# Edge layer 3 reordered with loaded comparison matrices, edge layer 1 interleaved, small maps on two row groups

**Profiler page.** One profiled execution on the slowest core, in us unless ns is written; L12 is line 12 of the kernel. 1 busy time (PEld: TensorE's weight loads), 2 busy tenths in 40 slices (PEclk: granted clock), 3 DMA queues, 4 the chain that ended last, 5 costly groups with the idle time before them and its releaser, 6 DMA issues. The chain is left out here.

```text
span 6852.4 us, 142378 instructions
## 1 busy us (share of the span) xinstructions
PE 5176.7 (76%) x33666; PEld 4717.2 (69%) x33666; DVE 5024.0 (73%) x17401; ACT 3619.9 (53%) x9222; POOL 4012.2 (59%) x4009
## 2 busy tenths in 40 slices
PE   3445999744458887998999566648888888886777
PEld 3334888644447776998777465548888888886777
DVE  2114888689976764776777599968888888886787
ACT  0001555478854445998555389953444444443555
POOL 5765555477756665776666466644444445442776
PEclk6556999955579998999999889977888888887777
DMA  7775555488855554887555489953333333332676
GB/s 134 117 111 132 157 157 158 118 226 234 232 163 150 149 148 131 231 229 201 156 155 160 113 249 268 262 161 76 78 78 78 78 78 78 78 78 61 183 195 183
DMA packets 835187, 1031.91 MB, mean 151 GB/s; under 512 B 239251, under 2 KB 544036, under 8 KB 834990
## 3 DMA queue, kind: packets, MB, share of 16 engines
q1 hardware_dynamic: 637454, 700.88, 36.2%
q0 software_dynamic: 183552, 298.16, 19.7%
q10 hardware_dynamic: 14112, 32.12, 1.6%
HBM read 632.17 MB, written 398.48 MB: 150 GB/s over the span
## 5 line engine op out<-in xcount | busy, mean ns | idle before, releaser
L475 POOL DMA_INDIRECT n_s_rows<-sums,n_s_idx x1568 | 1588.6, 1013 | 670.4 <-issue 444.7
L380 POOL DMA_INDIRECT l_e_g<-table_a,l_e_gidx x1176 | 1165.9, 991 | 1233.3 <-DVE l_rows L1985 601.5
L1893 ACT ACTIVATE l_turned<-l_turn_ps 128x384 f32<-128x384 f32 x784 | 365.3, 489 | 820.8 <-PE l_turn_ps L1793 813.7
L410 ACT ACTIVATE l_e_out<-l_e_sums 128x192 f32<-128x192 f32 (+3 forms) x1568 | 478.5, 311 | 413.3 <-PE l_e_sums L848 148.1
L1793 PE MATMUL l_turn_ps<-ident,l_msg 128*128 128x128 f32 x2352 | 436.7, 317 | 208.8 <-DVE l_msg L2009 202.7
L665 PE MATMUL l_m_ps<-l_w,l_turned 128*128 128x96 f32 (+2 forms) x3920 | 543.6, 270 | 2.7 <-ACT l_turned L713 1.8
L665 PEld LDWEIGHTS l_m_ps<-l_w,l_turned 128*128 128x128 f32 x3920 | 526.3, 192 | 18.0 <-ACT l_turned L713 16.5
L713 ACT ACTIVATE l_turned<-l_turn_ps 128x384 f32<-128x384 f32 (+1 forms) x784 | 335.1, 437 | 371.6 <-PE l_turn_ps L658 366.1
L380 POOL DMA_INDIRECT l_e_g<-table_x,l_e_gidx x392 | 395.0, 1008 | 230.0 <-DMA l_e_gidx<-in_edge_index 123.3
L380 POOL DMA_INDIRECT l_e_g<-table_c,l_e_gidx x392 | 433.0, 1105 | 131.2 <-issue 131.2
L1793 PEld LDWEIGHTS l_turn_ps<-ident,l_msg 128*128 128x128 f32 x2352 | 339.5, 178 | 218.7 <-issue 202.6
(11 more groups left out here) (280 smaller groups left out, 16707.1 us busy)
## 6 DMA issues: line engine op xcount, KB each, us to landing
l_e_drow<-in_dst_rows SPq DMA_DIRECT2D x392, 257.0 KB, 3.8
table_x<-n_x SPq DMA_DIRECT2D x196, 320.0 KB, 4.2
n_x<-table_x SPq DMA_DIRECT2D x196, 320.0 KB, 3.6
table_a<-n_f SPq DMA_DIRECT2D x196, 320.0 KB
sums<-l_e_out SPq DMA_DIRECT2D x98, 384.0 KB
sums<-l_e_out SPq DMA_DIRECT2D x98, 328.0 KB
sums<-l_e_out SPq DMA_DIRECT2D x98, 324.0 KB
table_a<-p_h ACTq DMA_DIRECT2D x98, 320.0 KB
```

Source lines behind the costliest of these rows:

```text
L380: pool.indirect_dma_start(out=self.rows_in[k][p][:, j, 0:D], out_offset=None, in_=table, in_offset=bass.IndirectOffsetOnAxis(ap=self.gathe ...
L410: act.activation(self.out[p][:, j, 0:self.width], self.o_ps[k % 2][:, 0:self.width], ACT.Copy).then_inc(self.sig["out_ready"], 1)
L475: pool.indirect_dma_start(out=self.rows[p][:, j, :], out_offset=None, in_=self.sums, in_offset=bass.IndirectOffsetOnAxis(ap=self.idx[p][:, ...
L1893: act.activation(turned[k % 2][:, :], turn_ps[k % 2][:, 0:3 * P], ACT.Copy).then_inc(sig["turn_taken"], 1)
```

**Timings so far.**

- time, median of 3 runs: 6823.76 us (6815.6 to 6824.22)
- the profiled execution's own time: 6854.22 us
- its span: 6852.4 us
- TensorE / VectorE / ScalarE / GpSimd busy: 76% / 73% / 53% / 59%
- granted clock, mean: 0.822
- 5000 to 5500 us (layer 3 edges): TensorE / VectorE / ScalarE / GpSimd busy: 431.6 / 424.7 / 205.7 / 242.4 us
- 3250 to 3900 us (layer 2 edges): granted clock: 0.96
- 1990 to 2610 us (layer 1 edges): granted clock: 1.00

**Task.**

```python
msg_s = (s_n @ Ws_src)[src] + (s_n @ Ws_dst)[dst]
msg_v = einsum(v_n, Wv_src)[src] + einsum(v_n, Wv_dst)[dst]
w1 = rbf @ W_rbf
m1_s, m1_v = _cg_tp(msg_s, msg_v, y0, y1, *split(w1))         # products, dots, crosses
a = leaky(m1_s @ W_alpha); a = sum(a * alpha_dot)             # logits, 4 heads
ex = exp(a - segment_max(a, dst)[dst]); alpha = ex / segment_sum(ex, dst)[dst]
val_s = m1_s @ Ws_val; val_v = einsum(m1_v, Wv_val) * sigmoid(val_s @ Wg)
m2_s, m2_v = _cg_tp(sigmoid(val_s), val_v, y0, y1, *w2)       # second product
h = concatenate([m2_s @ Ws_vlin, einsum(m2_v, Wv_vlin)])
agg = segment_sum(alpha * h, dst)
```

**Patch.**

- Layer 3's edge pass no longer computes `sel`. Layer 0 stores each `sel` to memory (256 KB a step) and layer 3 loads it, in the place of the row of destinations; it has four buffers of `sel`.
- Layer 3's stages stand in another order on TensorE, ScalarE and VectorE. The small weight map of a step is issued among the maps of logits and values, which now wait for `tail_taken`; `tail_ps` moves to the bank of the sums. `ve`, `c1`, `c2` and `dot` have one copy for each product. Work of the second product (its scaling by `e0`, in nine smaller ScalarE instructions) moves from VectorE to ScalarE. Three multiplications of `weighted` become one, for which ScalarE writes a wider exponential.
- Layer 1's maps of one step and sums of the step before are interleaved, tile by tile, as in layers 0 and 2.
- Layers 0, 1 and 2 have four row buffers for the gather instead of two.
- The small maps of layers 1 and 3 (`radial`, `weights`) use 64 of the rows for each of two halves of the step, as in layers 0 and 2.

```diff
 # EdgeCommon
+    def load_sel(self, sp, t, p4):
+        reach(sp, self.sig["summed"], SUB * t - 3 * SUB)
+        sp.dma_start(self.sel[p4]..., self.pr.sels[bass.ds(t * P, P), :]).then_inc(self.sig[f"sel_loaded{p4}"], 16)
+    def store_sel(self, act, t, p):
+        reach(act, self.sig["sel_made"], t + 1)
+        act.dma_start(self.pr.sels[bass.ds(t * P, P), :], self.sel[p]...).then_inc(self.sig[f"sel_stored{p}"], 16)
     def gather(self, pool, t, p4):
-        reach_gate(pool, sig[self.rows_read], t - 1, sig["pool_gate"])
+        reach_gate(pool, sig[self.rows_read], t - self.deep + 1, sig["pool_gate"])
...
 # edges_layer1, TensorE
-                for j in range(SUB):
-                    mm = pe.matmul(rad_ps[:, j, 0:D], feat[p][:, j * P:(j + 1) * P], w[:, cr:cr + D],
+                for j in (0, 2, 1, 3):
+                    c, rows = j % 2 * P, slice(j // 2 * NS, j // 2 * NS + NS)
+                    mm = pe.matmul(rad_ps[:, j, 0:D], feat[p][rows, c:c + P], w[rows, cr:cr + D], start=True, stop=True)
...
+            def map_and_sum(t, p):
+                maps, summing = present(t, T), present(t - 1, T)
+                if maps:
+                    reach(pe, sig["products"], t + 1)
+                    turn(t, p, 0)
                 reach(pe, sig["scaled"], t)
+                reach(pe, sig["sel_made"], t)
                 for k in range(SUB):
-                    if k + 1 < SUB:
+                    if maps and k + 1 < SUB:
                         turn(t, p, k + 1)
+                    if summing:
+                        sums(t - 1, 1 - p, k)
+                    if maps:
+                        linear(t, p, k)
-            rolled(pe, T, [(map_step, 1), (sum_step, 2), (radial, 0)])
+            rolled(pe, T, [(map_and_sum, 1, 1), (radial, 0)])
...
 # edges_layer3, TensorE
+                    if k == 2 and present(t, T):
+                        weights(t, p)
...
-            rolled(pe, T, [(turn_top, 4), (lambda t, p: heads_and_sums(t, p, (0, 1)), 4, 1), (turn_logits, 3),
-                           (lambda t, p: heads_and_sums(t, p, (2, 3)), 4, 1), (logits_values, 2), (weights, 1)])
+            rolled(pe, T, [(lambda t, p: turn_top(t, p % 2), 4), (lambda t, p: heads_and_sums(t, p, (0, 1, 2)), 4, 1),
+                           (lambda t, p: turn_logits(t, p % 2), 3), (lambda t, p: heads_and_sums(t, p, (3,)), 4, 1),
+                           (lambda t, p: logits_and_weights(t, p % 2), 1, 1)], 4)
 # edges_layer3, ScalarE
+            def second_and_sums(t, p):
+                u, q = t - 1, 1 - p
+                for k in range(-1, SUB):
+                    if present(u, T) and k + 1 < SUB:
+                        take(k + 1, tiles_before_second(u, T))
+                    if present(t - 2, T) and k >= 0:
+                        ec.take_out(act, t - 2, p, k)
+                    if k == 0 and present(t, T):
+                        open_gates(t, p)
+                    if k == 1 and present(u, T):
+                        exponentials(u, q)
+            def scalars_of_second(t, p):
...
+                act.activation(scalars(msg2[p]), half_tanh[:, :, 0:NS], ACT.Identity, bias=half_col[:, 0:1], scale=0.5)
+                for j in range(SUB):
+                    col = half_e0[:, bass.ds(t * SUB + j, 1)]
+                    act.activation(msg2[p][:, j, 0:NS], half_tanh[:, j, 0:NS], ACT.Identity, bias=col, scale=col)
+            def vectors_of_second(t, p):
+                reach(act, sig["values"], t + 1)
+                for j in range(SUB):
+                    ins = act.activation(scaled(msg2[p])[:, j, :, :], opened[:, j, :, :], ACT.Copy,
+                                         scale=pr.edge4[:, bass.ds(t * (SUB * 6) + 6 * j, 1)])
+                ins.then_inc(sig["second_scaled"], 1)
+            def first_and_second(t, p):
+                u, q = t - 1, 1 - p
+                for k in range(SUB):
+                    if present(t, T):
+                        take(k, tiles_before_first(t))
+                    if k == 0 and present(u, T):
+                        scalars_of_second(u, q)
+                    if k == 2 and present(u, T):
+                        vectors_of_second(u, q)
...
-            rolled(act, T, [(take_second, 4, 1), (exponentials, 4), (take_sides, 4), (take_first, 2), (gate, 2)])
+            rolled(act, T, [(second_and_sums, 3, 2), (take_sides, 4), (first_and_second, 2, 1), (take_values, 2)])
 # edges_layer3, VectorE
             def make_second(t, p):
-                dve.tensor_tensor(scaled(m), v, e_of(t, 0, 1).to_broadcast([P, SUB, 3, NV]), ALU.mult)
-                dve.tensor_tensor(m[:, :, 0:NS], scalars(m), e_0(t, NS), ALU.mult)
...
             def weigh(t, p):
-                for i in range(3):
-                    ins = dve.tensor_tensor(by_head(weighted[p][:, :, NS + NV * i:NS + NV * (i + 1)]), by_head(e_h[:, :, i, :]),
-                                            e.to_broadcast([P, SUB, HEADS, 8]), ALU.mult)
+                dve.tensor_tensor(weighted[p][:, :, NS:D]..., e_h[:, :, :, :], ex_of_vectors[...], ALU.mult)
...
-            rolled(dve, T, [(make_logits, 3), (subtract_top, 4), (open_values, 3), (maxima, 3), (make_second, 3),
-                            (lambda t, p: ec.make_sel(dve, t, p), 4), (weigh, 4), (make_first, 1)])
+            rolled(dve, T, [(open_rows, 1), (make_logits, 3), (subtract_top, 4), (open_values, 3), (weigh, 4), (maxima, 3), (make_second, 3),
+                            (make_first, 1)])
```

More of the change, by code:

```diff
@@ L337, with __init__ @@
 class EdgeCommon:
-    def __init__(self, pr, ctx, sig, tables, sums, rows_read, row_width=D, banks=2):
+    def __init__(self, pr, ctx, sig, tables, sums, rows_read, row_width=D, banks=2, sel_from_memory=False, deep=2):
         nc = pr.nc
-        self.pr, self.sig, self.tables, self.rows_read = pr, sig, tables, rows_read
+        self.pr, self.sig, self.tables, self.rows_read, self.deep = pr, sig, tables, rows_read, deep
         self.sums, self.width = sums
         width = self.width
-        for n in ("gathered0", "gathered1", "joined"):
+        for n in [f"gathered{p}" for p in range(deep)] + ["joined"]:
             sig[n] = pr.lasting.enter_context(nc.semaphore(f"{pr.name}_{n}"))
@@ L351, in __init__ @@
         self.gather_idx = [sb(f"e_gidx{p}", [P, 3 * SUB], I32) for p in range(4)]
-        self.rows_in = [[sb(f"e_g{k}_{p}", [P, SUB, row_width]) for p in range(2)] for k in range(len(tables))]
-        self.drow = [sb(f"e_drow{p}", [P, STEP + 2], I32) for p in range(2)]
-        self.sel = [sb(f"e_sel{p}", [P, SUB, P]) for p in range(2)]
+        self.rows_in = [[sb(f"e_g{k}_{p}", [P, SUB, row_width]) for p in range(deep)] for k in range(len(tables))]
+        if not sel_from_memory:
+            self.drow = [sb(f"e_drow{p}", [P, STEP + 2], I32) for p in range(2)]
+        self.sel = [sb(f"e_sel{p}", [P, SUB, P]) for p in range(4 if sel_from_memory else 2)]
         self.out = [sb(f"e_out{p}", [P, SUB, width]) for p in range(2)]
@@ L392, in store, with make_sel @@
             self.sig[f"stored{p}"], 16)
-    def make_sel(self, dve, t, p):
+    def make_sel(self, dve, t, p, kept=False):
         sig, pr = self.sig, self.pr
+        if kept:
+            reach(dve, sig[f"sel_stored{p}"], dma_count(t - 2, p, 16))
         reach(dve, sig[f"dst_loaded{p}"], dma_count(t, p, 16))
@@ L577, in edges_conv @@
         width = v_col + 3 * NV
-        ec = EdgeCommon(pr, ctx, sig, [(pr.table_a, 0)], into, "messages", D + 2 * NV, banks=1)
+        ec = EdgeCommon(pr, ctx, sig, [(pr.table_a, 0)], into, "messages", D + 2 * NV * cross, banks=1, deep=4)
         tp = TensorProduct(pr, ctx, sig, cross, "tp")
@@ L731, in _ @@
             act.wait_ge(sig["constants_set"], 8)
-            rolled(act, T, [(silu, 0)] + [(copies, 1)] * cross + [(take_both, 2, 1), (take_scalars, 2)])
+            rolled(act, T, [(lambda t, p: silu(t, p % 2), 0)] + [(copies, 1)] * cross
+                   + [(lambda t, p: take_both(t, p % 2), 2, 1), (lambda t, p: take_scalars(t, p % 2), 2)]
+                   + [(lambda t, p: ec.store_sel(act, t, p % 2), 3)] * keep_sel, 4)
+            if keep_sel:
+                for p in range(2):
+                    act.wait_ge(sig[f"sel_stored{p}"], 16 * (T // 2))
             ec.take_rest(act, m_ps)
@@ L747, in messages @@
                 reach(dve, sig["weights"], t + 1)
-                tp.emit(dve, t, p, ec.rows_in[0][p], w_ps, "messages")
+                tp.emit(dve, t, p % 2, ec.rows_in[0][p], w_ps, "messages")
             def combine(t, p):
-                ec.make_sel(dve, t, p)
+                ec.make_sel(dve, t, p, keep_sel)
                 reach(dve, sig["scalars_taken"], t + 1)
@@ L761, in combine @@
                                   ALU.add).then_inc(sig["combined"], 1)
-            rolled(dve, T, [(messages, 1), (combine, 2)])
+            rolled(dve, T, [(messages, 1), (lambda t, p: combine(t, p % 2), 2)], 4)
     finish_pass(nc, sig)
@@ L776, in edges_layer1 @@
```

(125 more changed lines are left out.)

98 lines of the change are left out of this document (48 added, 50 removed).

**Estimate beforehand.** The prediction took VectorE to bound layer 3's step once TensorE's waits shrink and its clock stays high. Its terms: 6824 - 300 (layer 3) + 10 (layer 1) - 15 (layer 2) + 5 (layer 0), about 6525 us, 8 in 10 between 6430 and 6660.

**Effect.** The kernel now needs 6.3% less time.

The changed kernel takes 6393.02 us (median of 4 runs, 6391.57 to 6400.02), against 6823.99 us before on the same chip: a ratio of 0.9365 (95% interval 0.9348 to 0.9383), 431 us less. The forecast was 6525 us with a range down to 6430, so the direction was right and the size too small by about a third.

A forecast was written before the change was run, and what follows sets the result against it.

The forecast's parts named there:

- What bounds layer 3: Layer 3's edge pass before: no engine full; TensorE waits for VectorE's first messages, clock falls to 0.56, heads take 9.1 us.
- The work that is left: Layer 3, per step: VectorE loses 1.7 us, leaving 12.8, about 13.3 with small gaps; TensorE under 12 us at full clock.
- The step of 14.0 us: Layer 3's edge pass: 14.0 us expected a step, ScalarE's new work delaying some maps; 300 us less over 98 steps.
- Layer 1, +10 us: Layer 1: small map saves 0.4 us, but sums no longer fill the time in which VectorE scales; about +10 us.
- Layers 2 and 0: Layer 2: four buffers spare waits for rows, about 15 us less; layer 0: stores beside a busy TensorE, +5 us.
- The way to the other side: Layer 3: ScalarE's fixed order holds TensorE back, step 17.4 us, layer 1 slower; about 6880 us; chance of slower 0.05.

**Why the prediction was right about the direction and wrong about the size.**

**The main cause.** The gain of 431 us comes mostly from layer 3's edge pass, 354 of the 461 us by which the two profiled spans differ: a step takes 13.3 us and not 16.9. TensorE no longer stands still once a step for the last of VectorE's messages (2.0 us a step before, 0.2 us after for the same wait), its granted clock there is 1.00 and not 0.82, and VectorE, 96% busy, sets the step. The runs split it, per step of layer 3:

| new order of layer 3 with | weight map last | weight map amid the maps |
|---|---|---|
| VectorE's old work | 15.33 us (6607 us in all) | 15.09 us (6591 us) |
| VectorE's reduced work | 16.16 us (6710 us) | 13.26 us (6393 us) |

The rest of the change there (the order of the stages, the tails in another bank, second copies, the shorter weight map) is worth 1.6 us a step, its parts not separated. The place of the weight map and the reduced work are worth 2.1 us together and nothing sure apart: the place alone moves the time less than the runs' intervals, and the reduced work alone costs 100 us. In the kernel before and in each of the five runs that changed layer 3, TensorE has one pause of 1.6 to 2.2 us a step, and a mean clock of 0.75 to 0.88. Only with both parts does the pause vanish; in the step read, the last message then comes 0.2 us after TensorE's last map. That the pause brings the clock down is read from these traces side by side: no run sets the pause or the clock alone.

**What bounds layer 3: right.** The prediction read from one step that TensorE waits, the clock falls and the heads take 9.1 us, so that no engine is full. It holds: with VectorE's work as it was and the weight map still last, the rest of the new order alone took the step from 16.9 to 15.33 us, and VectorE's busy time stayed at 14.4 us a step. So its work did not set the 16.9 us. The kernel before with nothing changed but the comparisons loaded decides nothing: one execution took 6758 us and three 6873 to 6907, against 6837.

**The work that is left: right.** The prediction gave VectorE 12.8 us of work and a floor of 13.3 a step, and TensorE under 12 us at full clock. Measured were 12.8 us busy (482.1 of 500 us) and a step of 13.26, and 11.6 us for TensorE.

**The step of 14.0 us: mis-sized.** The step that failed is the 0.7 us that the prediction added to the floor for maps delayed by ScalarE's new work. Nothing of it showed: the step took 13.26 us. The forecast also started from 17.1 us a step where the gathers give 16.9, which hid 20 us of the miss; 300 us less were forecast for layer 3 and 354 measured. ScalarE did get 9.3 us of work a step (9.5 forecast) and did delay maps: TensorE waits 43.9 us in 500 for its takes, not 9.1. But with the weight map in front of the second half, VectorE never waited for it, and TensorE was idle for 1.7 us of a 13.3 us step: the delays fell into time that it had to spare.

**Layer 1, +10 us: wrong in sign, -62 us, and the larger miss (72 us, against 54 in layer 3).** The step that failed is the weighing of the interleaving. The forecast gave the small map 0.4 us a step and let the interleaving lose more than that, as the sums no longer fill the time in which VectorE scales. The small map did save 0.4 us (0.81 us and not 1.25), and TensorE does wait now while VectorE scales:

```profile
PE l_pT_ps L857 <- DVE l_msg L951: 67.7, 70, 1.2
```

That is 1.0 us a step. But it waits for nothing else in the same 400 us, where before it waited 0.7 us a step for ScalarE, and its busy time fell from 5.6 to 4.8 us a step. With layer 1's maps and sums one after the other again the kernel took 6435 us and layer 1 587.9 us, so the interleaving gained 31 us where a loss was forecast. The other 31 us fall to row groups and buffers together, by subtraction.

Layer 1 after, timeline of TensorE around its pause:

```profile
2300.19 0.81 PE L850 MATMUL l_rad_ps<-l_w,l_feat 64*128 64x160 f32 x8
...
2302.43 0.44 PE L857 MATMUL l_pT_ps<-ident,l_prod 128*128 128x128 f32 x2 [1.05 <-DVE l_msg L951]
```

On the small map, the Trainium skill ("TensorE: Matmul & The Clock Gate", "Why this matters for your kernels") says that matmuls with few rows run concurrently when each lies in a row group of its own. The trace agrees in direction: the 8 matmuls of 160 columns take 0.81 us on 64 rows each, in two groups, and 1.25 us on all 128 in the kernel before.

**Layers 2 and 0: small misses.** Layer 2, where only the number of row buffers and their width changed, gained 26 us (15 forecast), the two not separated; layer 0 lost nothing that shows (5 us of loss forecast).

**The way to the other side** was that ScalarE holds TensorE back and the clock falls. It is no empty worry: with the weight map last the same ScalarE work stands between the maps and the time is 6710 us, slower than with all that work left on VectorE (6607). That ScalarE's instructions cause this difference is argued from the rows (TensorE waits 30.0 us for takes in 500, against 10.6), not shown by a run of its own; VectorE's own wait for the weight map, 71.1 us in 500 against 4.6, is a rival.

**What to carry to other kernels.**

Where several engines wait for each other in a ring, read for each the one wait per step that is longest, beside the clock behind it; here TensorE was 86% busy at a mean clock of 0.82 and 87% busy at 1.00, with a quarter more matmuls done. Taking away one cause of such a pause can move it to the next wait: in the kernel before, the weight map moved amid the maps ended the wait for the message, the wait for a shared PSUM bank took its place, and the time stayed (6828 us against 6832). In the new order the earlier weight map alone brought nothing sure and the reduced work alone a loss, where both together brought 2.1 us of a 15.3 us step. So test the parts of such a change together before any is thrown away, and try a small map that another engine waits for in front of work that nobody waits for; here it paid only once VectorE had less to do.

**What the runs showed of the hardware that was not expected.**

Layer 3's TensorE paused 1.6 to 2.2 us once in each step of 15 to 17.5 us in six kernels, and its clock was at half speed in much of what followed: mean 0.56 over the 9.1 us behind such a pause in the kernel before, 0.58 over the 16.4 us behind one with the weight map put last. The length of the pause does not order the kernels: 1.6 us a step went with a mean of 0.80 (the weight map moved alone in the kernel before), 2.2 us with 0.87 (both parts undone in the changed kernel). In layer 1 after, pauses of 1.0 us once in 5.7 us went with 1.00. The Trainium skill ("Perfetto Trace Analysis", "Matmul Optimizations") says that the engine scales its power with use, so that matmuls should run back to back; the traces agree as far as the clock shows it, with these numbers.

Less work for VectorE made the kernel slower: with the weight map last, 1.7 us a step taken from it, part of it given to ScalarE (7.0 to 9.2 us a step), took the time from 6607 to 6710 us.
